# Two scan steps per unit fed by GpSimd from a spread of the inputs in DRAM

**Profiler page.** How to read it: one execution, slowest core, us unless ns; L and a number is a source line. 1 busy time by engine, 2 the same in 40 slices (tenths; PEclk the granted TensorE clock), 3 DMA queues, 4 the chain that set the end, 5 groups by cost and what they waited for, 6 DMA issues and landing times. The chain is left out here.

```text
span 639.2 us, 6219 instructions
## 1 busy us (share of the span) xinstructions
PE 457.6 (72%) x1814; PEld 173.0 (27%) x1814; DVE 566.3 (89%) x520; ACT 327.5 (51%) x446; POOL 449.9 (70%) x215
## 2 busy tenths in 40 slices
PE   4588857866675777666767767666698538879975
PEld 2355212222221222122222212122253213233422
DVE  5668878999999999999998999999998999698592
ACT  1477785665476467557544953766645321321201
POOL 5533649969768976986797699669767527447752
PEclk9799898897879788899867989996888656989978
DMA  7605839857857995696599569657857575083000
GB/s 121 76 1 144 188 104 248 204 145 190 206 133 195 191 206 145 186 207 163 150 201 206 148 182 200 171 136 194 204 131 198 148 171 126 1 196 85 1 17 17
DMA packets 30869, 94.84 MB, mean 148 GB/s; under 512 B 6016, under 2 KB 8064, under 8 KB 30720
## 3 DMA queue, kind: packets, MB, share of 16 engines
q1 hardware_dynamic: 30336, 94.05, 60.5%
q0 software_dynamic: 512, 0.53, 2.2%
HBM read 80.93 MB, written 5.24 MB: 135 GB/s over the span
## 5 line engine op out<-in xcount | busy, mean ns | idle before, releaser
L635 POOL TENSOR_TENSOR arena<-arena 128x1024 f32<-128x1024 f32 x128 | 302.4, 2369 | 97.1 <-DVE arena L1295 95.3
L1295 DVE TENSOR_TENSOR_SCAN arena<-arena,u 128x1024 f32<-128x1024 f32 x128 | 292.5, 2285 | 16.1 <-ACT arena L940 6.0
L940 ACT ACTIVATE arena<-arena,a_cur 128x1024 f32<-128x1024 f32 x126 | 143.9, 1148 | 125.8 <-DMA arena<-dl_hbm 125.0
L1663 PE MATMUL u<-stack,sel 128*128 128x512 f32 x248 | 109.4, 526 | 121.0 <-DVE arena L1295 118.7
L1281 DVE TENSOR_TENSOR u<-u,arena 128x1024 f32<-128x1024 f32 x128 | 154.7, 1209 | 5.1 <-PE u L1663 3.0
L1663 PEld LDWEIGHTS u<-stack,sel 128*128 128x128 f32 x248 | 44.3, 216 | 226.7 <-DVE arena L1295 205.0
L1638 PE MATMUL y<-arena,cst 128*32 128x512 f32 x512 | 83.6, 732 | 5.8 <-POOL arena L635 5.8
L1834 PE MATMUL u<-arena 128*64 128x512 f32 x256 | 62.7, 634 | 3.5 <-DVE arena L1411 3.5
L663 POOL TENSOR_TENSOR arena<-arena 128x1024 f32<-128x1024 f32 x12 | 28.4, 2375 | 21.0 <-PE u L1834 20.9
L663 POOL TENSOR_TENSOR arena<-arena,hn 128x1024 f32<-128x1024 f32 x12 | 28.6, 2395 | 12.1 <-PE u L1834 9.1
L1457 PE MATMUL p_bank<-arena 64*128 64x512 f32 x56 | 31.0, 677 | 5.2 <-ACT arena L717 5.2
(11 more groups left out here) (376 smaller groups left out, 638.2 us busy)
## 6 DMA issues: line engine op xcount, KB each, us to landing
arena<-dl_hbm SPq DMA_DIRECT2D x126, 512.0 KB, 4.6
arena<-x_hbm SPq DMA_DIRECT2D x16, 512.0 KB, 11.2
dl_hbm<-arena SPq DMA_DIRECT2D x8, 512.0 KB, 4.2
stack<-hi SPq DMA_DIRECT2D x16, 256.0 KB, 6.4
stack<-lo SPq DMA_DIRECT2D x16, 256.0 KB, 7.1
wraw<-in_wpack SPq DMA_DIRECT2D x4, 385.5 KB
arena<-in_lattice SPq DMA_DIRECT2D x1, 1024.0 KB, 8.3
arena<-in_spack SPq DMA_DIRECT2D x1, 768.0 KB, 8.2
```

Source lines behind the costliest of these rows:

```text
L635: nc.gpsimd.tensor_tensor(hst[t % H_RING], hst[t % H_RING], crep[unit[1]], ALU.mult).then_inc(hc_done, 1)
L940: nc.scalar.activation(dta[t % A_RING], dta[t % A_RING], ACT.Exp, scale=a_cur[:, g:g + 1]).then_inc(dta_ready, 1)
L1295: nc.vector.tensor_tensor_scan(hst[s % H_RING], dta[s % A_RING], u_pair[s % 2][:, :], 0.0, ALU.mult, ALU.add).then_inc(scan_done, 1)
L1663: last = nc.tensor.matmul(u_pair[t % 2][:, half * H:(half + 1) * H], sel[:, SEL + g * P:SEL + (g + 1) * P], stack[b][:, o:o + H], start=Tr ...
```

**Old kernel.**

| what | before |
|---|---|
| time, median of 3 runs | 636.68 us |
| the profiled execution: time, span | 640.99 us, 639.2 us |
| VectorE busy | 566.3 us (89%) |
| TensorE matmuls busy | 457.6 us (72%) |
| GpSimd busy | 449.9 us (70%) |
| ScalarE busy | 327.5 us (51%) |
| DMA | 94.84 MB, mean 148 GB/s |
| VectorE busy from 255 to 315 us | 58.56 of 60 us |
| GpSimd busy from 255 to 315 us | 48.73 of 60 us |
| DMA share from 255 to 315 us | 0.70 |

**Reference program.**

```python
xi = silu(conv(x) + convb)
delta = softplus(dbc[..., :DTR] @ dtw.T + dtb)
Bm, Cm = dbc[..., DTR:DTR + N], dbc[..., DTR + N:]
dA = exp(delta[..., None] * A)
bx = (delta * xi)[..., None] * Bm[:, :, None, :]
def step(h, t):
    da, b_, c = t
    h = da * h + b_
    return (h, einsum('bdn,bn->bd', h, c))
y = scan(step, h0, (dA, bx, Cm)) + Dp * xi
```

**Patch.** Steps 3 and 11 of a unit (only 11 in the first unit; 3, 7, 11 and 15 in the last), 17 steps in all out of 128, are fed in another way. `uu` is stored to DRAM once per unit, and for such a step SyncE spreads its 8 rows straight into the step's tile of the state ring. GpSimd multiplies that tile by B in place, two steps ahead, right after its multiplication by C in the same slot. VectorE does not multiply by B for the step; its scan reads the input from the ring tile and writes the states over it. The two matmuls of the step drop out, so its PSUM pair is free, and ScalarE writes the decays there. Some semaphores are merged to make room for the new ones. The move of `lo` also waits for the store of `uu`.

```diff
 SECOND_AT, PREP_AT = {0: (0,), 1: (1,), 2: (2,), 3: (3,), 4: (4,)}, {
     5: (0, 1), 6: (3, 4), 7: (5, 6), 8: (7, 8)}
 DIRECT = 4
+FED, FED_LAST = (3, 11), (3, 7, 11, 15)
 DUMMIES = 6
 Q = H // 2
 
...
 
 def unit_no(unit):
     return 2 * unit[0] + unit[1]
+
+
+def fed_steps(unit):
+
+    if isinstance(unit[0], int) and unit == (0, 0):
+        return FED[1:]
+    return FED_LAST if isinstance(unit[0], int) and unit == (BLOCKS - 1, 1) else FED
+
+
+def fed_place(unit, s):
+
+    steps = fed_steps(unit)
+    return steps.index(s) + len(FED) - len(steps[:2])
+
+
+def fed_no(unit, s):
+
+    return 4 * unit[0] + (2 * unit[1] + fed_place(unit, s))
+
+
+def fed_turn(unit, s):
+
+    k = fed_place(unit, s)
+    return k % 2, 2 * unit[0] + (unit[1] + k // 2 + k % 2)
+
+
+def driven_no(unit, s):
+
+    before = sum(k <= s for k in fed_steps(unit))
+    first = isinstance(unit[0], int) and unit == (0, 0)
+    return 2 * (STEPS - 2) * unit[0] + ((STEPS - 2) * unit[1] + s + (1 if first else 2) - before)
 
 
 def first_no(i, b):
...
                 ops.tensor_tensor(dl, dl, scr_c, ALU.add).then_inc(dt_made, 1)
             if s == 7:
                 eng.wait_ge(dt_made, w + 1)
+                eng.wait_ge(uu_stored, 16 * w)
                 ops.tensor_tensor(uu, dl, xi[b], ALU.mult).then_inc(u_made, 1)
             if s == 10:
                 eng.wait_ge(hi_made, w + 1)
                 if not (isinstance(unit[0], int) and w == 0):
-                    eng.wait_ge(lo_moved, 32 * w)
+                    eng.wait_ge(stack_moved, 64 * w)
                 ops.tensor_tensor(lo[:, :], uu, hi[:, :].bitcast(F32), ALU.subtract).then_inc(lo_made, 1)
 
         block = ctx.enter_context(nc.Block())
...
             def slot(cur, prev, nxt, s):
 
                 unit, t = (cur, s + 3) if s + 3 < STEPS else (nxt, s + 3 - STEPS)
+                if unit is not None and t in fed_steps(unit):
+
+                    n, g = step_no(unit, t), group_of(t)
+                    if isinstance(n, int) and n < STEPS:
+                        sp.wait_ge(uu_stored, 16)
+                    sp.wait_ge(hc_summed, n + 1 - H_RING)
+                    sp.dma_start(hst[t % H_RING],
+                                 uu_hbm[unit[1], g * GR:(g + 1) * GR, :].unsqueeze(0).to_broadcast([NS, GR, T])) \
+                        .then_inc(uu_spread[fed_turn(unit, t)[0]], 16)
                 if unit is not None:
                     n, b = step_no(unit, t), unit[1]
                     if isinstance(n, int) and n == 2:
...
                     sp.wait_ge(dt_made, w + 1)
                     sp.dma_start(dl_hbm[b], dl).then_inc(dl_stored, 16)
                 if s == 10:
-                    move(hi, hi_made, hi_moved, unit, 0)
+                    store_inputs(unit)
+                    move(hi, hi_made, stack_moved, unit, 0)
                 if s == 11:
-                    move(lo, lo_made, lo_moved, unit, 1)
+                    move(lo, lo_made, stack_moved, unit, 1)
+
+            def store_inputs(unit):
+                sp.wait_ge(u_made, unit_no(unit) + 1)
+                sp.dma_start(uu_hbm[unit[1]], uu).then_inc(uu_stored, 16)
 
             def move(src, made, moved, unit, k):
                 b, w = unit[1], unit_no(unit)
...
                     if (k, side) == (0, 1):
 
                         sp.wait_ge(dl_stored, 16 * w + 16)
+                    if (k, side) == (1, 1) and not (isinstance(w, int) and w == 0):
+
+                        sp.wait_ge(uu_stored, 16 * w + 16)
                     sp.dma_start(stack[b][k * D:(k + 1) * D, side * T:(side + 1) * T].bitcast(F32),
                                  src[side * D:(side + 1) * D, :].bitcast(F32)).then_inc(moved, 16)
 
             def second(k):
                 if k == 0:
-                    move(hi, hi_made, hi_moved, (0, 0), 0)
+                    move(hi, hi_made, stack_moved, (0, 0), 0)
                 if k == 1:
-                    move(lo, lo_made, lo_moved, (0, 0), 1)
+                    move(lo, lo_made, stack_moved, (0, 0), 1)
+                if k == 4:
+                    store_inputs((0, 0))
 
             def normalise(unit, s):
                 i, b = unit
...
                     pool.wait_ge(prep_read, prep_no(unit, K_C, 1))
                 pool.wait_ge(scan_done, step_no(unit, t) + 1)
                 nc.gpsimd.tensor_tensor(hst[t % H_RING], hst[t % H_RING], crep[unit[1]], ALU.mult).then_inc(hc_done, 1)
+                if cur is not None and s + 2 in fed_steps(cur):
+
+                    k, turn = fed_turn(cur, s + 2)
+                    pool.wait_ge(uu_spread[k], 16 * turn)
+                    nc.gpsimd.tensor_tensor(hst[(s + 2) % H_RING], hst[(s + 2) % H_RING], brep[cur[1]], ALU.mult) \
+                        .then_inc(fed, 1)
 
             def normalise(unit, s):
                 pool_norm(pool, nc.gpsimd, unit, s)
...
                         act.wait_ge(a_copied, unit[0] + 1)
                     g = group_of(t)
                     act.wait_ge(dl_spread[t % A_RING], 16 * turn_no(unit, t) + (0 if t % A_RING < 2 else 16))
-                    nc.scalar.activation(dta[t % A_RING], dta[t % A_RING], ACT.Exp,
-                                         scale=a_cur[:, g:g + 1]).then_inc(dta_ready, 1)
+                    decay = dta[t % A_RING]
+                    if t in fed_steps(unit):
+                        act.wait_ge(scan_done, n - 1)
+                        decay = u_pair[t % 2][:, :]
+                    nc.scalar.activation(decay, dta[t % A_RING], ACT.Exp, scale=a_cur[:, g:g + 1]).then_inc(dta_ready, 1)
                 if cur is not None and is_last(cur) and cur[1] == 0 and s in (12, 14):
 
                     b = s // 2 - 6
...
                         dve.wait_ge(u_mm, 2)
                     elif s == 0:
                         dve.wait_ge(prep_read, prep_no(cur, K_B, 1))
-                    dve.wait_ge(u_mm, n + 1)
-                    nc.vector.tensor_tensor(u_pair[s % 2][:, :], u_pair[s % 2][:, :], brep[b], ALU.mult) \
-                        .then_inc(bx_done, 1)
+                    if s in fed_steps(cur):
+                        dve.wait_ge(fed, fed_no(cur, s))
+                    else:
+                        dve.wait_ge(u_mm, driven_no(cur, s))
+                        nc.vector.tensor_tensor(u_pair[s % 2][:, :], u_pair[s % 2][:, :], brep[b], ALU.mult) \
+                            .then_inc(bx_done, 1)
                 if s == 3 and prev is not None:
 
                     w = unit_no(prev)
...
                 if cur is not None:
                     if not (isinstance(n, int) and n < H_RING):
                         dve.wait_ge(hc_summed, n + 1 - H_RING)
-                    dve.wait_ge(bx_done, n + 1)
                     dve.wait_ge(dta_ready, n + 1)
-                    nc.vector.tensor_tensor_scan(hst[s % H_RING], dta[s % A_RING], u_pair[s % 2][:, :], 0.0,
-                                                 ALU.mult, ALU.add).then_inc(scan_done, 1)
+                    if s in fed_steps(cur):
+                        nc.vector.tensor_tensor_scan(hst[s % H_RING], u_pair[s % 2][:, :], hst[s % H_RING], 0.0,
+                                                     ALU.mult, ALU.add).then_inc(scan_done, 1)
+                    else:
+                        dve.wait_ge(bx_done, driven_no(cur, s))
+                        nc.vector.tensor_tensor_scan(hst[s % H_RING], dta[s % A_RING], u_pair[s % 2][:, :], 0.0,
+                                                     ALU.mult, ALU.add).then_inc(scan_done, 1)
 
             def close(b, k):
                 mine = slice(b * J * D, (b + 1) * J * D)
...
                 elif begins and t == 3:
                     pe.wait_ge(scan_done, 2)
                     direct(3, uu, bank[2:4], None)[1].then_inc(u_mm, 1)
-                elif unit is not None and not (begins and t < 2):
+                elif unit is not None and not (begins and t < 2) and t not in fed_steps(unit):
                     n, b = step_no(unit, t), unit[1]
                     if t == (DIRECT if begins else 0):
-                        pe.wait_ge(hi_moved, 32 * unit_no(unit) + 32)
-                        pe.wait_ge(lo_moved, 32 * unit_no(unit) + 32)
+                        pe.wait_ge(stack_moved, 64 * unit_no(unit) + 64)
                     pe.wait_ge(scan_done, n - 1)
                     side, g = divmod(group_of(t), NG // 2)
                     for half in range(2):
```

More of the change, by code:

```diff
@@ L217, in tower_kernel @@
         dl_hbm = nc.dram_tensor("dl_hbm", (NB, P, T), F32, kind="Internal").ap()
+        uu_hbm = nc.dram_tensor("uu_hbm", (NB, P, T), F32, kind="Internal").ap()
         x3_hbm = nc.dram_tensor("x3_hbm", (NB, D, T), F32, kind="Internal").ap()
@@ L367, in tower_kernel @@
         outw_in = sem("outw_in")
-        dl_stored = sem("dl_stored")
+        dl_stored, uu_stored = sem("dl_stored"), sem("uu_stored")
+        uu_spread, fed = [sem(f"uu_spread{k}") for k in range(2)], sem("fed")
```

(22 more changed lines are left out.)

**Forecast.** VectorE was taken to bound the step loop, going from product to scan almost without gap. 636.7 us less 21 for removed products plus 3 for transfers and GpSimd's tight place gave about 618.7 us, range 614.5 to 625.

**Outcome.** Run time went down by 1.3%.

| kernel | runs | median | range |
|---|---|---|---|
| before | 20 | 637.37 us | 635.46 to 642.88 us |
| changed | 20 | 629.28 us | 626.36 to 635.30 us |

The ratio is 0.987, with a 95% interval of 0.985 to 0.989. The kernel is 8.1 us (1.3%) faster, where about 18 us were forecast, and its time lies above the forecast range of 614.5 to 625 us. The profiled execution of the changed kernel took 630.71 us, with a span of 628.9 us; that of before had been 3.6 us above its median, so the two spans lie 10.3 us apart.

A forecast was written before the change was run, and what follows sets the result against it.

The forecast's parts named there:

- The removal, 17 products of 1.21 to 1.29 us: VectorE's step loop: one product by B fewer at 17 steps, saving 20.6 to 21.9 us, scans keeping their length.
- What is added lies beside that path: Outside VectorE's product-to-scan path: GpSimd's 17 products, 40.3 us, fit its 97.1 us of waiting; ScalarE gets no added work.
- The tightest place, step 11 of a middle unit, with one microsecond left: GpSimd's product would end about 328.5 us, VectorE wanting it at 329.5; the 8-tile ring takes up GpSimd's later lag.
- Three microseconds for transfers and GpSimd together: Charge of 3 us on VectorE for late decays from 17 more spreads and 8 stores, and for GpSimd's tight place.
- The way to a slower kernel, two long waits for decays in each unit: Added transfers delay spreads: two 2.9 us waits per unit, 46.4 us less 21, give about 662 us; slower had chance 0.05.
- one wait of 2.9 us in each of 8 units: Milder case of transfers delaying the spreads in each unit: claimed to leave the kernel still faster.

**Why the prediction was right in part and missed its range.**

The kernel became faster by 8.1 us, from 637.4 to 629.3; 618.7 us were forecast, and 625 at the most. **The main cause of the miss is that work put on GpSimd was not free for VectorE, which bounds the kernel.** That makes up about half of it: in the profiled executions 11.6 us of the forecast saving are missing, and 5.6 us of these go back to GpSimd. The largest single piece is an instruction outside the diff: VectorE's `d_mat`, which writes a tile of 128 by 128 once per layer, rose from 0.26 to 1.42 us in three of its four executions, because GpSimd's new product for step 3 was then running. That is 3.5 us. With `d_mat` alone moved one slot earlier, into a gap of GpSimd, it took 0.26 us again and each of the three units gained 1.15 us. The other piece is the first unit, with 2.1 us.

Point by point:

- **The removal, 17 products of 1.21 to 1.29 us.** Right in mechanism: the products fell by 20.5 us of busy time. The size was right at step 11 from the second unit on, where the stretch from scan to scan fell by 1.3 us (3.5 to 2.2 in units 2 to 7). At step 3 it was a little too large: there a product with the silu gate stands between product and scan, and the stretch fell by 1.13 us (4.45 to 3.32), in the last unit by 0.05, since VectorE waited 1.4 us there for TensorE's sum over the states.
- **"What is added lies beside that path."** This is the step that failed. It set GpSimd's 40.3 us against its 97.1 us of waiting over the whole run and looked for places where VectorE waits for a semaphore. Two things were missed. VectorE can be held by GpSimd without a semaphore, inside its own instruction, as `d_mat`, which works from SBUF to SBUF, was; that is the 3.5 us. The trace of before had a case of it: in the first unit `d_mat` took 0.77 us and ended 0.08 us after a GpSimd product. And a sum over the run says nothing of the first unit, where before the change GpSimd was busy for 32.81 of 32.82 us after a wait of 7.8 us for ScalarE. There the product taken off VectorE was worth nothing: VectorE waited 4.5 us for GpSimd at step 11, and the unit grew by 0.84 us where 1.29 us were to be saved, 2.1 us lost. (This is a net: steps 11 and 15 took 3.0 us more, steps 4, 6 and 7 took 2.4 us less, and why these were shorter is open.) With the product for step 11 put one slot earlier in GpSimd's queue VectorE waited for ScalarE instead (4.7 us), and with ScalarE's queue reordered as well for TensorE (4.1 us); the unit stayed at 63.8 to 63.9 us, against 64.1 to 64.3.
- **The tightest place, step 11 of a middle unit, with one microsecond left.** Right for the unit that was looked at, the fifth: GpSimd's product ended at 326.04 and its scan began at 327.15 us. It was not the tightest place of the kernel; that was the same step of the first unit.
- **Three microseconds for transfers and GpSimd together.** The share of the transfers was about right: VectorE's waits for late decays in units 3 to 7 rose from 2.1 to 3.6 us (2.8 in a second trace), and fell to 0.5 us with the added transfers cut to 1/32; that kernel's ratio to before, 0.9808 (0.9765 to 0.9851), is lower by more than that but not sharply so. The share of GpSimd was far too small: 5.6 us where the whole charge was 3.
- **The way to a slower kernel, two long waits for decays in each unit,** did not come about; the longest such wait in units 3 to 7 was 1.2 us. The forecast also said that one wait of 2.9 us in each of 8 units would leave the kernel faster; that sum was wrong, for 23.2 us are more than the 21 us saved and would have left it about 2 us slower.

By the two profiled executions, whose spans differ by 10.3 us, the account of what is missing from 17 x 1.29 = 21.9 us is: 3.5 us for `d_mat`, 2.1 us in the first unit, about 1.5 us of late decays, 1.0 us for the smaller saving at step 3 in six units, and 1.7 us ahead of the loop and behind it. What is left, about 1.8 us, is the net of small pieces: 86 steps that lasted 3.50 us now last 3.51 to 3.55 (1.5 us together), four steps in units 2, 4 and 6 last 0.2 to 0.3 us more (1.1 us), and unit 8 lost 1.2 us at step 3 and won 1.7 us at a wait of step 6 that varies from trace to trace. What lengthened the steps was not tried. The time ahead of the loop varied by 1.4 us between the traces of the changed kernel and its variants (57.3 to 58.7 us), so its share may be chance.

Times alone separate these pieces weakly. The changed kernel with `d_mat` moved took 0.9789 of the time before (0.9747 to 0.9832), the changed kernel itself 0.987 (0.985 to 0.989) and, measured again, 0.9882 (0.984 to 0.9924). The first of these was measured on a chip on which the changed kernel was not timed; the kernel with only the product of step 11 moved, whose trace shows hardly a gain (a span of 628.4 us against 628.9), had 0.9825 there, and `d_mat` moved was 2.3 us faster than it (629.72 to 627.42). That `d_mat` is the largest piece is shown by the traces; that mending it pays 2 to 4 us is what the times suggest, the larger figure from 630.77 to 626.55 us where it was mended together with two reorderings that left the first unit's length unchanged. With `d_mat` and the product moved and the added transfers cut together, the kernel was 15.5 us under the one before, so these three together do not make up all that is missing from the 21 us.

**What to carry to other kernels.**

When work moves to GpSimd, list what the bounding VectorE does from SBUF to SBUF near it, however small, and see what GpSimd is doing at that moment; `d_mat`, the one case here, grew in busy time and showed up in no list of waits, so compare lengths line by line, and look in the trace of before for an instruction whose longest execution is far above its shortest (0.77 against 0.26 us for `d_mat`). Look for the stretch where the engine that receives the work has the least room, not at its idle time over the run or in a typical unit. When a reordering removes a wait and the stretch keeps its length, follow the wait that took its place; here three in turn led back to GpSimd's work.

**What the hardware showed that was not expected.**

A VectorE instruction of 0.26 us took 1.42 us beside a GpSimd product and ended 0.09 us after it (295.80 against 295.71 us); before the change one took 0.77 us and ended 0.08 us after another (62.88 against 62.80 us). VectorE's scans, with one operand in PSUM, kept 2.27 to 2.29 us. An Exp of 128 by 1,024 from ScalarE took 1,117 ns into PSUM and 1,147 ns into SBUF.
